# Three PSUM banks in turn for the small products of the second batch, up to its first feed-forward product

**Profile.** How to read it: one execution, slowest core, us unless ns; L and a number is a source line. 1 busy time by engine, 2 the same in 40 slices (tenths; PEclk the granted TensorE clock), 3 DMA queues, 4 the chain that set the end, 5 groups by cost and what they waited for, 6 DMA issues and landing times. The chain is left out here.

```text
span 436.1 us, 9656 instructions
## 1 busy us (share of the span) xinstructions
PE 390.3 (90%) x3758; PEld 227.1 (52%) x3758; DVE 359.4 (82%) x592; ACT 314.5 (72%) x405; POOL 78.9 (18%) x152
## 2 busy tenths in 40 slices
PE   7787986887978989999998999999989999988897
PEld 6574322233433655654664555554745466457687
DVE  3869899798788899998888899988989988955533
ACT  2428876587767799688977899588976897792542
POOL 6422152570000112900000205700000000001000
PEclk9989979599899999999999999999999999999999
DMA  6655489915335000054351000143300000000000
GB/s 149 179 148 132 87 272 208 241 29 141 71 78 142 2 2 2 8 128 88 65 126 60 2 2 2 31 84 74 68 21 2 0 2 2 3 2 12 2 0 14
DMA packets 25472, 29.16 MB, mean 67 GB/s; under 512 B 4182, under 2 KB 19532, under 8 KB 25428
## 3 DMA queue, kind: packets, MB, share of 16 engines
q1 hardware_dynamic: 23408, 24.99, 24.1%
q0 software_dynamic: 1488, 3.25, 3.4%
q10 hardware_dynamic: 532, 0.32, 0.2%
HBM read 16.61 MB, written 1.84 MB: 42 GB/s over the span
## 5 line engine op out<-in xcount | busy, mean ns | idle before, releaser
L1289 DVE TENSOR_TENSOR tiles<-score,maskT 128x1024 f32<-128x1024 f32 (+1 forms) x208 | 248.1, 1217 | 23.3 <-PE score L764 20.4
L979 ACT ACTIVATE tiles<-tiles 128x1024 f32<-128x1024 f32 (+1 forms) x208 | 209.4, 1051 | 19.1 <-DVE tiles L1289 17.9
L815 PE MATMUL pv<-tiles,vals 128*9 128x256 f32 (+1 forms) x1664 | 114.1, 394 | 0.9 <-DVE osum L1349 0.8
L764 PE MATMUL score<-qstack,kstack 51*128 51x256 bf16 (+1 forms) x832 | 83.5, 282 | 16.8 <-DVE tiles L1289 16.8
L764 PEld LDWEIGHTS score<-qstack,kstack 51*128 51x128 bf16 (+1 forms) x832 | 25.0, 97 | 85.8 <-issue 43.7
L852 PE MATMUL ffn<-w,hid 128*128 128x128 f32 x512 | 64.6, 280 | 2.1 <-DVE xs L1375 1.3
L842 PE MATMUL ffn<-xn2T,w 128*128 128x256 f32 x256 | 64.3, 391 | 0.5 <-DVE xs L1375 0.5
L852 PEld LDWEIGHTS ffn<-w,hid 128*128 128x128 f32 x512 | 59.8, 192 | 6.8 <-issue 3.3
L815 PEld LDWEIGHTS pv<-tiles,vals 128*9 128x9 f32 (+1 forms) x1664 | 36.0, 91 | 47.8 <-issue 22.2
L842 PEld LDWEIGHTS ffn<-xn2T,w 128*128 128x128 f32 x256 | 45.3, 190 | 11.8 <-issue 3.9
L988 ACT ACTIVATE hid<-ffn,bias_cols 128x256 f32<-128x256 f32 x64 | 26.7, 468 | 31.2 <-PE ffn L842 29.9
(11 more groups left out here) (199 smaller groups left out, 297.7 us busy)
## 6 DMA issues: line engine op xcount, KB each, us to landing
mask_nat<-in_mask_Bx1xSxS_ff_dram SPq DMA_DIRECT2D x24, 256.0 KB, 4.0
kstack<-kpart SPq DMA_DIRECT2D x64, 75.0 KB
kstack<-kpart SPq DMA_DIRECT2D x64, 50.0 KB
ctx_nat<-in_ctx_dram SPq DMA_DIRECT2D x12, 256.0 KB, 3.5
w<-in_L_ffn_W_dram SPq DMA_DIRECT2D x1, 2048.0 KB, 11.8
kstack<-kpart SPq DMA_DIRECT2D x60, 25.0 KB
q_three<-hid POOLq DMA_DIRECT2D x4, 192.0 KB, 3.8
qstack<-q_three POOLq DMA_DIRECT2D x2, 288.0 KB, 10.1
```

The source lines that it names most:

```text
L764: last = nc.tensor.matmul(to[0:k, a * BANK + j * S:a * BANK + (j + 1) * S], kstack[rt, pair, ch * P:ch * P + k], qstack[rt, b, pair], star ...
L815: last = nc.tensor.matmul(pv[32 * j:32 * j + HD + 1, 0:S], vals[0:k, ch, 4 * hg + j, :], tiles[0:k, g % NB, at:at + S], start=(ch == 0), s ...
L979: nc.scalar.activation(tiles[0:k, g % NB, :], tiles[0:k, g % NB, :], ACT.Exp).then_inc(exp_done, 1)
L1289: return nc.vector.tensor_tensor(tiles[0:k, buffer, :].rearrange("p (h s) -> p h s", h=4), scores[0:k, :].rearrange("p (h s) -> p h s", h= ...
```

**Starting point.**

| | before |
|---|---|
| device time, median of 3 | 439.38 us |
| the profiled execution's own time | 440.75 us |
| its span in the trace | 436.1 us |
| TensorE (PE) busy | 390.3 us (90%) |
| VectorE (DVE) busy | 359.4 us (82%) |
| ScalarE (ACT) busy | 314.5 us (72%) |
| 120 to 130 us: PE, DVE, ACT busy of 10 | 7.01, 8.16, 5.79 us |
| 130 to 140 us: PE, DVE, ACT busy of 10 | 7.90, 8.71, 7.00 us |
| 140 to 150 us: PE, DVE, ACT busy of 10 | 10.00, 8.16, 7.85 us |

**Reference program.**

```python
# x [4, 256, 128], ctx [4, 1601, 128], mask [4, 1, 256, 1601], all float32
xn = layernorm(x)
q, k, v = xn @ Wq + bq, ctx @ Wk + bk, ctx @ Wv + bv        # split into 16 heads of 8
scores = einsum('bhqd,bhkd->bhqk', q, k) / sqrt(128) + mask * -1e9
x = x + (softmax(scores) @ v) @ Wo + bo
xn2 = layernorm(x)
pn, sn = l2norm(xn2 @ Wp), l2norm(sim_matrix)
top_v, top_i = top_k(pn @ sn.T / temperature, 2)
comb = sum(one_hot(top_i, 8) * softmax(top_v)[..., None], axis=-2)
h = gelu(einsum('bsd,edf->ebsf', xn2, W1) + b1)             # F = 512
x = x + einsum('ebsd,bse->bsd', einsum('ebsf,efd->ebsd', h, W2) + b2, comb)
```

**Modification.**

`alone` is the number of the first misc step that no longer takes its bank from the turn of three. It moves from the second batch's slot 0 to its slot 19 (`UP_SLOTS[0]` is 19). `bank_of`, `used_before` and the wait of the first two feed-forward products read it, and are unchanged.

```diff
             first_after = len(steps)
             steps += after
-            alone = len(before) + sum(len(at_slot[0, slot]) for slot in range(SLOTS))
+            alone = len(before) + sum(len(at_slot[b, slot]) for b in range(2) for slot in range(SLOTS)
+                                      if b == 0 or slot < UP_SLOTS[0])
 
             def bank_of(n):
```

**Forecast.** VectorE, the busier engine in this stretch, was taken to set the gain by its idle time behind TensorE's waits: 1.08 + 0.61 + 0.8 = 2.5 us, less about a tenth. 439.4 - 2.4 = 437.0 us, range 435.4 to 438.9.

**Outcome.** New time over old: 0.9879, so faster.

The changed kernel took 435.39 us (median of 22 runs, 432.26 to 441.34) where the kernel before, timed anew beside it, took 440.76 us (22 runs, 438.76 to 444.52): a ratio of 0.9879, 95% interval 0.9859 to 0.9899. That is 1.2% faster, about 5.3 us. Some executions are slower at a lower granted clock: the medians are of all runs, the ratios and intervals of the fast runs alone.

The account below looks back on a forecast made before the run.

Parts of the forecast that it names:

- four waits of TensorE for a bank: Second batch, slots 10 to 18: waits for read-outs of oT, onT, wo and kT, 4.3 us together, all would go.
- slots 0 to 8 of the batch: Second batch's first steps: no wait for a bank worth counting, so no gain there.
- the waits for oT and onT: Second batch: TensorE's waits of 2.0 and 0.5 us, counted as VectorE's idle 1.08 and 0.61 us for the scores.
- the wait for wo: Second batch: TensorE's 1.0 us wait, counted as nothing, since VectorE was busy with the layer norm's statistics.
- the wait for kT: Second batch: TensorE's 0.8 us wait, explaining 0.8 of VectorE's 1.04 us idle for the transpose xnT.
- other limits: Places where the pv products in front of the scores become the limit: a tenth or so taken off the gain.
- TensorE's whole 4.3 us: Case where all of TensorE's bank waits in slots 10 to 18 counted: 435.1 us; no chance of its own given.

Follow-up runs that it names:

- the first of these experiments: The changed kernel with the turn of three banks only through slot 8 of the second batch: 440.32 us against 441.12 for the kernel before, ratio 0.9957.

**Why the prediction was right in its direction, and half too small.**

The main cause of the outcome: TensorE no longer waits for the bank of the small products in slots 10 to 18 of the second batch, that is for the read-outs of oT and onT (transposes of the attention's output), wo (its projection), ctxT and kT (a transpose and a product for the next batch's keys). Between VectorE's mask additions of slots 9 and 24 of that batch the kernel took 29.92 us before and 25.56 us after, 4.36 us less; behind it the traces are alike. 437.0 us with a range of 435.4 to 438.9 was forecast and 435.39 measured, at the range's lower edge; against the kernel before timed beside it, 5.3 us were gained where 2.4 were forecast. That the time still lies at the range's edge is luck in part: the forecast starts from 439.38 us, and the same kernel took 440.76 us beside the changed one; 439.38 less 5.3 is 434.1 us. Point by point:

- **That four waits of TensorE for a bank, 4.3 us together, would go.** Right, but there were five. The first kT stood 0.3 us for the read-out of the last ctxT, which had the same bank, and was left out of the sum; that wait went too. No run takes it out alone. After the change TensorE waits for a score bank, 1.4 us in three pieces, and in slot 20, where all steps have one bank again, the weights of a kT wait 0.44 us for the read-out of the gate.
- **That slots 0 to 8 of the batch give nothing.** Right: with the turn of three banks through slot 8 alone, slot 0 to slot 9 took 13.30 us as before, and slot 9 to slot 24 took 29.94 us.
- **That the waits for oT and onT are worth VectorE's idle time behind them, 1.08 + 0.61 = 1.7 us.** Too small: with the turn through slot 12, where the other waits stay, 2.21 us were gained. VectorE's additions had also stood apart within the pairs: two pairs took 2 x 2.53 = 5.06 us before, and the four in a row take 4.60 us, which is 0.46 us more. With these short gaps VectorE's idle time comes to 2.15 us.
- **That the wait for wo (1.0 us) is worth nothing, as VectorE was busy with the layer norm's statistics and didn't stand.** This is the step that failed. With that wait alone taken out of the kernel before, 1.21 us were gained; with it alone put back into the changed kernel, 0.61 us were lost. VectorE indeed began its next addition no sooner. But TensorE was ahead from there on, came to the transpose xnT four slots later that much sooner, and VectorE's idle time for xnT (the transpose of the layer norm's result) fell from 1.04 to 0.24 us. The other 0.4 us were short gaps just before it.
- **That the wait for kT is worth 0.8 us.** Slightly too small: taken out alone it gave 0.99 us, measured from slot 16 to slot 24.
- **That about 0.1 us would be lost to other limits; the sum 2.4 us.** The sum was too small, and the loss too. With banks changed for oT and onT, for wo and for kT, one group at a time, 2.21 + 1.21 + 0.99 = 4.41 us were gained, and 4.36 with all together. The prediction named TensorE's whole 4.3 us (435.1 us) as a case beyond its low end. The measured 4.36 us is near it, but not as that sum has it. From the start of one step to the start of the step that had waited for it, the five places give 2.13 (oT), 0.67 (onT), 1.17 (wo), 0.48 (ctxT) and 0.94 us (kT), 5.4 us together. About 1.0 us of that was spent again: 0.8 on two waits for a score bank that weren't there before, and 0.3 at the gate's read-out, less small gains elsewhere.

Why TensorE's time counted and not VectorE's, though both are busy most of this stretch: at slots 19 and 20 TensorE has the gate, eight feed-forward matmuls and a key product between two score products. VectorE stood 1.21 us for the second of them before and still 0.88 us after. Ahead of a place where TensorE sets the pace, what TensorE gains is gained, unless it is spent on a wait for a score bank before. That is what happened to part of the wait for wo put back alone: 1.4 us came back, 0.61 us were lost, as TensorE no longer stood 0.60 us for a score bank nor for the gate's read-out.

A wait costs TensorE a little more than its row says. From the start of wo's matmuls to that of the transposes behind them it took 1.72 us in the kernel before and 0.55 us with the bank changed, 1.17 us for a wait of 1.01. Without the wait the second step starts 0.16 us before the modelled end of the first; with it, that overlap is gone. Its weights begin to load at 132.36 us there, together with its matmuls and after the wait, but at 129.69 us with the bank changed, while wo's matmuls run from 129.25 to 129.96 and its own start at 129.80. The Trainium skill, TensorE: Matmul & The Clock Gate (Step-by-step: what each phase is for), says that weight loads are pulled ahead of matmuls in flight, where the row groups don't conflict or the load goes to the background weight buffer, with the matmuls themselves in program order. The trace agrees that the loads run ahead, without showing which of the two conditions holds: where nothing waits, as in the changed kernel, the weights of the first ctxT begin to load at 121.10 us, while the matmuls of oT run from 120.93 to 121.37.

The Trainium skill, Perfetto Trace Analysis (Matmuls), says that independent matmul groups should rotate through different PSUM banks, so that the read-out of one overlaps the matmuls of the next. The trace agrees where the reader was late: 4.36 us in the ten steps of slots 9 to 18. In slots 0 to 8, where no row shows TensorE waiting for a bank, the same rotation changed nothing: 13.30 us from slot 0 to slot 9 with and without it.

What stays open is about 1 us. The ratio says 5.3 us, its interval 4.5 to 6.2; the trace says 4.36, just outside it. Executions of equal mean granted clock (0.98) were 4.2 us apart, so the rest would fit to how the half-clock periods fell in the runs; that is argued and not shown. A second timing gave 0.9869 with an interval of 0.9808 to 0.9929 and nearly the same mean clock for both kernels (0.970 and 0.969), too wide to settle it. Also open is why the gain of single waits didn't show in whole times: with wo's wait alone taken out, the trace gained 1.21 us and the time was 442.7 us against 441.12, ratio 1.0044 with an interval of 1.0 to 1.0089.

**What to carry to other kernels.**

In an in-order engine a wait isn't priced by who stood idle right behind it. Follow the engine that waited to the next place where another engine waits for it: if that engine was still busy at the first, the gain passes it and arrives at the second. As a first estimate, take all waits of that kind from the waiting engine's rows, the short ones too, add the overlap of the steps that each wait had cost (here 0.16 to 0.2 us), and take off what the engine will wait out elsewhere on the way (here 0.8 us for score banks and 0.3 at the gate's read-out). Gaps too short to be marked as idle count too: four additions one after the other show them only in their spacing. For effects of a few microseconds, the distance between two fixed instructions around the change tells theories apart where whole times, which move with the granted clock, don't.

**What the runs showed of the hardware.**

- The schedule repeats almost exactly wherever the clock is full: slot 9 to slot 24 took 29.92 and 29.94 us in two executions without the effect, 25.56 and 25.58 us in two with it, while the whole times of the kernel before spread from 437.68 to 445.39 us beside the first of these experiments.
- The half clock falls in other places from one execution to the next with the same work. From 50 to 100 us, where the programs do the same, the mean was 0.83 in one profile and 0.93 in another; from 380 to 400 us it was 1.00 and 0.91. A straight line through all the executions of these kernels whose clock is on record, with a level for each kernel, gives about 2.4 us of time for a difference of 0.01 in the mean granted clock, with a scatter of 1.2 us about it, as large as the gain from one wait. The mean clock isn't the whole account either: at equal mean clock the line puts the kernel with wo's wait alone taken out at 0.3 us above the kernel before, where its trace gained 1.21 us from slot 9 to slot 24.
